# Cosine scores of an attention step on 8 cores: f32 products over 16 rows in place of stacked bf16 parts

## The chip, the cores and the metric

The kernel runs on the eight cores of one Trainium2 chip; each core takes two of the sixteen sequences and holds all weights. There is no exchange between cores. The metric is the device time in microseconds of the slowest core. The engines are called by the names of the profile: PE (TensorE), DVE (VectorE), ACT (ScalarE), POOL (GpSimd) and SP (SyncE, which issues the DMAs here).

## What is computed

A sequence of 512 tokens with 256 features passes a layer norm, a Mamba block with a state of 16, a mixture of 8 experts, a feed-forward step, an attention step and the feed-forward step once more, each with a residual. The change concerns the attention step, of which this is the core:

```
q, k = l2norm(q per head), l2norm(k per head)      # 16 heads of 16 features
cos = einsum('bhsd,bhtd->bhst', q, k)
g_dist = arccos(clip(cos, -1 + 1e-7, 1 - 1e-7))
score = (1 + g_dist) ** -3.2
n_r, n_c = score.sum(-1), score.sum(-2)
k_tilde = score / n_r[..., :, None] / n_c[..., None, :]
out = (k_tilde / k_tilde.sum(-1, keepdims=True)) @ v
```

The derivative of arccos grows without bound near 1, so `cos` is wanted with the accuracy of f32.

## The kernel before

The program has three blocks with a barrier between them: the Mamba part of the first sequence, the Mamba part of the second beside the experts of the first, and a last block with everything else. The change touches the last block alone. Its work is listed in one order, made by `attention_order` (L229): each engine runs the steps that name it, in that order, and engines meet only at semaphores. `beside` (L145) merges two lists of steps in proportion to weights given by hand, so a changed weight or count of steps shifts where all the steps of the two lists fall with regard to one another.

The steps of the attention, for sequence `q`, are `t_stats` and `t_ln` (layer norm and transposes), `t_qkv` (projection of 128 tokens; POOL squares q and k), `t_squares` (DVE sums the squares of a head into `ss`), `t_norm` (ACT turns `ss` into inverse norms by a log and an exponential, DVE multiplies q and k with them) and `t_turn` (PE transposes q and k into a PSUM bank pair). In the kernel before, DVE splits the transposed values in `t_turn` (L814) into three bf16 parts (`qk_part`), SP spills these to DRAM (`spill`, L509), waits for that, and loads them back as stacks (`stack`, L515): for 8 heads at a time, each of 8 pairs of parts fills 16 of the 128 rows, in 16 DMAs, so that one bf16 product over 128 rows (`t_make`, L1324) adds up the 8 partial products. The stacks of heads 8 to 15 of a sequence go into the same tiles, after the products of the first 8.

Heads are worked in groups of four, two sequences by four groups. A group takes 16 `t_make` steps: PE makes the scores of 128 keys by 512 queries in one of two banks of `pa`, DVE clamps them into `score` (L831; a step that begins a group also waits on `pv_mm`, that is on the values product of two groups before, whose scores lay in the same half of `score`). Then ACT takes two logs per head (`t_log`); their difference is formed by POOL for even heads and by DVE for odd ones (`t_diff`; the log of the head after next waits for it). Per half group follow `t_tanh`, `t_atan`, `t_log1` and `t_weigh` on ACT, with tables loaded between the kinds. DVE sums the finished scores (`t_sum`) and scales the values (`t_keys`), PE multiplies them (`t_values`), transposes (`t_o_turn`) and DVE divides (`t_o_norm`). The products of the next group stand beside the ACT steps of the present one. The experts (`up`, `silu`, `down`, `mix`), the two feed-forward steps (`ffn_...`) and the qkv steps of the second sequence are merged into the same order; SP's `w_1_load` and `w_2_load` bring the experts' weights, and SP runs its steps in order as well, the spill and the stacks among them.

Of the kernel before, what the change touches and what calls it, by code (L numbers as in the profile page):

```python
# [52 lines left out]
PARTS = 3  # L53
PAIRS = ((0, 0), (0, 1), (1, 0), (0, 2), (1, 1), (2, 0), (1, 2), (2, 1))
# [168 lines left out]
def qkv_steps(q):  # L223
    s = [(2, ("t_stats", q)), (3, ("t_ln", q))] + [x for j in range(J + 1) for x in ([(2, ("t_qkv", q, j))] if j < J else []) + ([(1, ("t_squares", q, j - 1))] if j else [])]
    s += [(2, ("t_norm", q)), (3, ("t_turn", q, 0)), (3, ("t_turn", q, 1)), (0, ("spill", q))]
    return s


def attention_order():  # L229
# [14 lines left out]
    def group(g):  # L244
# [18 lines left out]
        if g % 2 == 0 and g + 2 < groups and g != NG - 2:  # L263
            s += [(0, ("stack", (g + 2) // 2))]
# [6 lines left out]
    order += [("stack", 0)] + [x for _, x in take(30)]  # L271
# [7 lines left out]
    order += [x for _, x in s[cut:max(cut, made)]] + [("stack", NG // 2)]  # L279
    order += beside(s[max(cut, made):], [(8, ("brought",))] + heads(NG))  # L280
# [12 lines left out]
def program(nc, io):  # L293
# [4 lines left out]

    parts_dram = nc.dram_tensor("qk_parts", (NB, P, PARTS, 2 * KD, T), BF16, kind="Internal").ap()

    with ExitStack() as whole:
# [42 lines left out]
        qkp = sb("qk_part", [PARTS, 2 * KD, T], BF16)  # L344
# [21 lines left out]
        class QkvScratch:  # L366


            def __init__(self, flat, nt, bank, turn_bank):
                at = J * D  # L370
                self.vt = flat[:, 0:at].rearrange("p (j d) -> p j d", d=D)
                self.qk = flat[:, at:at + J * 2 * D].rearrange("p (j c) -> p j c", j=J)
                at += J * 2 * D
                self.sq = flat[:, at:at + 4 * D].rearrange("p (b c) -> p b c", b=2)
                self.rest = flat[:, at:at + 2 * T].rearrange("p (c t) -> p c t", t=T)
# [49 lines left out]
        qk_ready = sem("qk_ready"); qk_turned = sem("qk_turned"); qkt_taken = sem("qkt_taken"); parts_ready = sem("parts_ready")  # L425
        spilled = sem("spilled"); stack_loaded = sem("stack_loaded")
# [46 lines left out]
        def block_of(order, mamba=None, moe=None, direct=False, ffn=(), qkv=(), att=None, starts=False):  # L473
# [3 lines left out]
            with nc.Block() as block:  # L477

                @block.sync
                def _(sp):  # L480
# [28 lines left out]
                    def spill(q):  # L509

                        sp.wait_ge(parts_ready, 2 * (q + 1))
                        sp.dma_start(parts_dram[q], qkp[:]).then_inc(spilled, 16)
                        sp.wait_ge(spilled, 16 * (q + 1))

                    def stack(i):  # L515

                        if i:

                            sp.wait_ge(s_mm, i * HC * J)
                        src = parts_dram[i // 2].rearrange("(h d) a c t -> a c d h t", d=DH)  # L520
                        for n, (a, b) in enumerate(PAIRS):
                            rows = slice(n * DH, (n + 1) * DH)
                            sp.dma_start(att["q_stack"][rows], src[a, i % 2]).then_inc(stack_loaded, 16)
                            sp.dma_start(att["k_stack"][rows], src[b, KD + i % 2]).then_inc(stack_loaded, 16)

                    run(order, w_1_load=w_1_load, w_2_load=w_2_load, spill=spill, stack=stack)
# [9 lines left out]
                def _(dve):  # L536
# [277 lines left out]
                    def t_turn(q, k):  # L814

                        w, i = qkv[q], 2 * q + k
                        part = lambda n: qkp[:, n, 2 * k:2 * k + 2]
                        dve.wait_ge(qk_turned, i + 1)
                        if q:

                            dve.wait_ge(spilled, 16 * q)
                        chq.step(dve.tensor_copy(part(0), w.bank))
                        dve.tensor_tensor(w.rest, w.bank, part(0), ALU.subtract).then_inc(qkt_taken, 1)
                        dve.wait_ge(qkt_taken, i + 1)
                        chq.step(dve.tensor_copy(part(1), w.rest))
                        dve.tensor_tensor(part(2), w.rest, part(1), ALU.subtract).then_inc(parts_ready, 1)
                        if k == 0:
                            dve.wait_ge(parts_ready, i + 1)
# [616 lines left out]
```

## Time and profile before

| | us |
|---|---|
| median of 3 timed runs | 1120.27 |
| lowest and highest | 1119.14, 1128.71 |
| span of the profiled execution (slowest core) | 1118.1 |
| spans of the eight cores | 1112.1 to 1118.1 |
| busy in it: PE, DVE, ACT, POOL | 651.1, 786.2, 604.4, 236.4 |

The span is the time from the first to the last instruction in one profiled execution; what lies around it is not in the trace, and no time other than the span stands there for that execution. The median of the timed runs is 2.2 us above the span. The last block runs from about 453 us to the end. PE's busy times are modelled and hold the latency of a product, so the pace of products is read from their starts. An f32 product is two records on PE, a bf16 product or an f32 transpose one.

### The profile page before, as it was taken

The page shows a single profiled execution, that of the slowest core. Times are in us where ns is not written, and L with a number is a line of the kernel's source. Part 1 is how long each engine was busy: PE and PEld are TensorE (multiplying, and loading weights), DVE is VectorE, ACT ScalarE, POOL GpSimd, SP SyncE. Part 2 cuts the span into 40 slices and gives each one's busy share as a digit, 9 for nine tenths or more (in the row PEclk, how much of TensorE's full clock was granted, in tenths as well). Part 3 has the DMA queues.
Part 4 walks back from the last instruction along what each step waited for, and adds up shares of the span by engine and source line. Part 5 has one row for each costly group of instructions (what it writes and reads, how often), then busy time and mean ns, then how long its engine had stood idle before and what let it go on. Part 6 is the DMA issues. An engine that isn't in the chain of part 4 may idle for free.

```text
span 1118.1 us, 6195 instructions; the slowest of 8 cores (1112.1 to 1118.1 us)
## 1 busy us (share of the span) xinstructions
PE 651.1 (58%) x2072; PEld 352.2 (32%) x2072; DVE 786.2 (70%) x862; ACT 604.4 (54%) x450; POOL 236.4 (21%) x96
## 2 busy tenths in 40 slices
PE   4711111369988862699986777857152535455277
PEld 2200000234654442447652443433110212123044
DVE  4699999778999998443644467686975686583432
ACT  1752222037655530112112798894979999999400
POOL 0225555202255443000101103031112030311000
PEclk9755555678999986689997898978565668688579
DMA  8000000020212000201174061000350070000000
GB/s 250 1 0 0 0 0 0 1 76 19 64 50 76 19 1 0 76 2 55 38 121 105 19 76 19 0 1 0 83 50 0 8 68 0 0 1 19 0 1 19
DMA packets 18287, 36.76 MB, mean 33 GB/s; under 512 B 2104, under 2 KB 12864, under 8 KB 17872
## 3 DMA queue, kind: packets, MB, share of 16 engines
q1 hardware_dynamic: 18256, 36.38, 15.3%
q8 instruction: 16, 0.26, 0.1%
q14 instruction: 15, 0.12, 0.0%
HBM read 32.17 MB, written 4.19 MB: 33 GB/s over the span
## 4 chain that ended last, share of the span: by engine, by line
ACT 21%; PE 17%; DVE 12%; issue 6%; DMA 2%; POOL 1%; SPq 1%; DVEq 0%; ACTq 0%
ACT score L1081 4%; ACT score L1076 4%; PE pb L1245 3%; ACT score L1071 3%; ACT score L1086 3%; ACT log_m L1060 3%; DVE n_c L851 2%; ACT L97 2%; PE pb L1257 2%; PE pb L1273 2%; DVE score L837 2%; DMA w<-in_w 1%; POOL score L1127 1%; ACT score L1062 1%; PE pa L1283 1%
## 5 line engine op out<-in xcount | busy, mean ns | idle before, releaser
L1003 ACT ACTIVATE decay<-delta_dx,neg_a 128x511 f32<-128x511 f32 x128 | 81.8, 709 | 136.1 <-DVE state L647 133.6
L1127 POOL TENSOR_TENSOR score<-score,log_m 128x2048 f32<-128x2048 f32 x16 | 73.1, 4566 | 364.1 <-ACT score L1062 364.1
L647 DVE TENSOR_TENSOR_SCAN state<-decay,state 128x2048 f32<-128x2048 f32 x32 | 143.7, 4491 | 1.1
L1245 PE MATMUL pb<-mt,w 128*128 128x512 f32 x256 | 122.4, 614 | 9.9 <-DMA w<-in_w 9.9
L1257 PE MATMUL pb<-w,h 128*128 128x256 f32 x512 | 124.2, 401 | 5.7 <-issue 5.7
L1342 PE MATMUL pb<-score,v_n 128*32 128x512 f32 x256 | 46.2, 887 | 124.6 <-DVE v_n L864 124.6
L1257 PEld LDWEIGHTS pb<-w,h 128*128 128x128 f32 x512 | 103.9, 203 | 28.7 <-issue 14.1
L97 ACT ACT_TABLE_LOAD x58 | 74.4, 1283 | 67.8 <-PEq L441 66.2
L1114 POOL TENSOR_TENSOR y<-y,state 128x1024 f32<-128x1024 f32 x30 | 71.0, 2366 | 132.7 <-DVE state L647 132.7
L851 DVE TENSOR_REDUCE n_c<-score 128x4 f32<-128x2048 f32 x32 | 71.6, 2279 | 35.8 <-ACT score L1086 35.8
L837 DVE TENSOR_SCALAR score<-pa 128x512 f32<-128x512 f32 x128 | 81.0, 683 | 10.9 <-PE pa L1331 9.4
L1111 POOL TENSOR_TENSOR y<-y,state 128x1024 f32<-128x1024 f32 x30 | 70.8, 2359 | 70.5 <-DVE state L654 69.4
L1060 ACT ACTIVATE log_m<-score 128x2048 f32<-128x2048 f32 x32 | 60.8, 1900 | 45.4 <-DVE score L837 26.1
L1189 PE MATMUL pa<-bc,pick 96*128 96x512 bf16 x32 | 16.4, 513 | 117.3 <-DVE state L654 117.3
L1331 PE MATMUL pa<-q_stack,k_stack 128*128 128x512 bf16 x128 | 53.6, 456 | 47.1 <-DVE score L837 47.1
L641 DVE TENSOR_TENSOR state<-delta_dx,pa 128x2048 f32<-128x2048 f32 x32 | 73.0, 2282 | 3.2 <-POOL y L1114 3.2
L654 DVE TENSOR_TENSOR state<-state,pa 128x2048 f32<-128x2048 f32 x32 | 73.0, 2280 | 0.6
L1245 PEld LDWEIGHTS pb<-mt,w 128*128 128x128 f32 x256 | 50.1, 198 | 59.5 <-issue 47.5
L1062 ACT ACTIVATE score<-score 128x2048 f32<-128x2048 f32 x32 | 61.1, 1910 | 1.0
L1342 PEld LDWEIGHTS pb<-score,v_n 128*32 128x32 f32 x256 | 10.1, 155 | 156.7 <-DVE v_n L864 128.5
L1081 ACT ACTIVATE score<-score,acos_bias 128x4096 f32<-128x4096 f32 x16 | 58.5, 3700 | 0.1
L1071 ACT ACTIVATE score<-score 128x4096 f32<-128x4096 f32 x16 | 57.1, 3610 | 2.3 <-DVE score L844 2.2
(201 smaller groups left out, 1107.2 us busy)
## 6 DMA issues: line engine op xcount, KB each, us to landing
w<-in_w SPq DMA_DIRECT2D x32, 512.0 KB, 3.5
q_stack<-qk_parts SPq DMA_DIRECT2D x32, 128.0 KB, 8.3
k_stack<-qk_parts SPq DMA_DIRECT2D x32, 128.0 KB, 8.9
qk_parts<-qk_part SPq DMA_DIRECT2D x2, 1536.0 KB, 5.5
xa<-in_x SPq DMA_DIRECT2D x2, 512.0 KB, 3.4
w_in<-in_w_in SPq DMA_DIRECT2D x1, 1024.0 KB, 7.7
out<-x_res SPq DMA_DIRECT2D x2, 512.0 KB, 2.9
w_gate<-in_w_gate SPq DMA_DIRECT2D x1, 768.0 KB
```

The costliest lines, as they stand in the source:

```text
L97: self.act.preload_act_table_set(name)
L641: dve.tensor_tensor(state[:, n % 2], dx, pa[:, 0:1, :].to_broadcast([P, C, T]), ALU.mult).then_inc(u_done, 1)
L647: dve.tensor_tensor_scan(out=flat, data0=decay[:, n % 2].rearrange("p c t -> p (c t)"), data1=flat, initial=0.0, op0=ALU.mult, op1=ALU.add ...
L837: dve.tensor_scalar(att["score"][:, g % 2, h % HG, t], pa[:, i % 2], -1.0 + 1e-7, 1.0 - 1e-7, ALU.max, ALU.min).then_inc(cos_ready, 1)
L851: cht.inc(dve.tensor_reduce(att["n_c"][:, hh], att["score"][:, g % 2, hh], AX.X, ALU.add))
L1003: last = act.activation(decay[:, n % 2, c, 1:], delta[:, c, 1:], ACT.Exp, scale=neg_a[:, c, n:n + 1])
L1060: act.activation(att["log_m"][:, h % 2], s, ACT.Ln, scale=-1.0, bias=1.0).then_inc(logm_done, 1)
L1071: act.activation(pair(g, hf), pair(g, hf), ACT.Tanh, scale=0.25).then_inc(tanh_done, 1)
L1081: act.activation(pair(g, hf), pair(g, hf), ACT.Ln, scale=-2.0, bias=acos_bias[:, 0:1]).then_inc(log1_done, 1)
L1127: pool.tensor_tensor(s, s, att["log_m"][:, h % 2], ALU.subtract).then_inc(diff_pool, 1)
L1245: last = pe.matmul(bank, w_1[:, e % 2, k, f * P:(f + 1) * P], mt[:, k], start=k == 0, stop=k == KD - 1)
L1257: last = pe.matmul(pd[:, j // 2, (j % 2) * D:(j % 2 + 1) * D], h1[:, e % 2, f, j * P:(j + 1) * P], w_2[:, e % 2, f, :], start=f == 0, stop ...
```

## The change

The transposed q and k stay in f32 in one tile, `qk_t`, for each sequence. A head's 16 features must begin at a multiple of 32 rows to be an operand, so every 128 columns are transposed twice: once as they are (even heads then begin at rows 0, 32, 64, 96) and once from 16 columns further (odd heads). `t_turn` becomes four steps of 8 transposes and one DVE copy, in place of two steps of 8 transposes and four DVE operations. `t_make` multiplies over the 16 rows of a head, in f32. The spill, the stacks and their DRAM tensor are gone, and with them 66 of SP's 122 rows. The weights of the steps in the order change with it: the `t_turn` steps count 2 each where they counted 3, and the filler `brought`, which kept the first products of the second sequence behind the stack load, counts 2 where it counted 8. Two wait conditions follow: the products of a sequence wait for its four copies, and for nothing of SP.

```diff
+TILES = 2 * KD * 2
+def head_rows(h, which):
+    return (h // HC % KD * 2 + which) * 2 + h % 2, h % HC // 2 * 32
 def qkv_steps(q):
-    s += [(2, ("t_norm", q)), (3, ("t_turn", q, 0)), (3, ("t_turn", q, 1)), (0, ("spill", q))]
+    s += [(2, ("t_norm", q))] + [(2, ("t_turn", q, i)) for i in range(TILES // 2)]
 def attention_order():
-        if g % 2 == 0 and g + 2 < groups and g != NG - 2:
-            s += [(0, ("stack", (g + 2) // 2))]
-    order += [("stack", 0)] + [x for _, x in take(30)]
+    order += [x for _, x in take(30)]
-    order += [x for _, x in s[cut:max(cut, made)]] + [("stack", NG // 2)]
-    order += beside(s[max(cut, made):], [(8, ("brought",))] + heads(NG))
+    order += [x for _, x in s[cut:max(cut, made)]]
+    order += beside(s[max(cut, made):], [(2, ("brought",))] + heads(NG))
 # DVE
-                    def t_turn(q, k):
-                        w, i = qkv[q], 2 * q + k
-                        part = lambda n: qkp[:, n, 2 * k:2 * k + 2]
-                        dve.wait_ge(qk_turned, i + 1)
-                        if q:
-                            dve.wait_ge(spilled, 16 * q)
-                        chq.step(dve.tensor_copy(part(0), w.bank))
-                        dve.tensor_tensor(w.rest, w.bank, part(0), ALU.subtract).then_inc(qkt_taken, 1)
-                        dve.wait_ge(qkt_taken, i + 1)
-                        chq.step(dve.tensor_copy(part(1), w.rest))
-                        dve.tensor_tensor(part(2), w.rest, part(1), ALU.subtract).then_inc(parts_ready, 1)
+                    def t_turn(q, i):
+                        dve.wait_ge(qk_turned, q * TILES // 2 + i + 1)
+                        dve.tensor_copy(att["qk_t"][:, q, 2 * i:2 * i + 2], qkv[q].bank).then_inc(qkt_taken, 1)
 # PE
-                    def t_turn(q, k):
-                        w, i = qkv[q], 2 * q + k
+                    def t_turn(q, i):
+                        w = qkv[q]
                         pe.wait_ge(qk_ready, q + 1)
-                        if k:
-                            pe.wait_ge(qkt_taken, i)
-                        for c in range(2):
-                            a = (2 * k + c) * P
+                        if i:
+                            pe.wait_ge(qkt_taken, q * TILES // 2 + i)
+                        for odd in range(2):
+                            a = i % 2 * D + i // 2 * P + odd * DH
                             for j in range(J):
-                                last = pe.transpose(w.bank[:, c, j * P:(j + 1) * P], w.qk[:, j, a:a + P], ident[:])
+                                last = pe.transpose(w.bank[:, odd, j * P:(j + 1) * P], w.qk_flat[:, j * 2 * D + a:j * 2 * D + a + P], ident[:])
 def t_make(h, t):
-                        if h % HC == 0 and t == 0:
-                            pe.wait_ge(stack_loaded, 2 * len(PAIRS) * 16 * (h // HC + 1))
+                        if h % H == 0 and t == 0:
+                            pe.wait_ge(qkt_taken, (h // H + 1) * TILES // 2)
                         if i >= 2:
                             pe.wait_ge(cos_ready, i - 1)
-                        pe.matmul(pa[:, i % 2], att["k_stack"][:, h % HC, t * P:(t + 1) * P], att["q_stack"][:, h % HC],
-                                  start=True, stop=True).then_inc(s_mm, 1)
+                        (qt, r), (kt, _) = head_rows(h, 0), head_rows(h, 1)
+                        q_t, k_t = (att["qk_t"][r:r + DH, h // H, x] for x in (qt, kt))
+                        pe.matmul(pa[:, i % 2], k_t[:, t * P:(t + 1) * P], q_t, start=True, stop=True).then_inc(s_mm, 1)
```

The new order moves instructions at several places; two carry terms of the prediction. The first is on DVE, at the keys of the third group (the last copy to `v_n`) and what follows: `score<-pa` is the clamp of a `t_make` step, `score<-score,log_m` a `t_diff`, `o_t<-pb` the copy of `t_o_turn`. Before:

```order
L858 RECIPROCAL n_c<-n_c 128x8
L861 TENSOR_TENSOR v_n<-val,n_c 128x8x16
L864 COPY v_n<-n_c 128x8
L844 TENSOR_TENSOR score<-score,log_m 128x2048 x2
L870 COPY o_t<-pb 128x512
L837 TENSOR_SCALAR score<-pa 128x512
```

And now:

```order
L827 RECIPROCAL n_c<-n_c 128x8
L830 TENSOR_TENSOR v_n<-val,n_c 128x8x16
L833 COPY v_n<-n_c 128x8
L806 TENSOR_SCALAR score<-pa 128x512 x3
L813 TENSOR_TENSOR score<-score,log_m 128x2048
L806 TENSOR_SCALAR score<-pa 128x512
L813 TENSOR_TENSOR score<-score,log_m 128x2048
L806 TENSOR_SCALAR score<-pa 128x512 x2
L839 COPY o_t<-pb 128x512
```

Three clamps of head 16, the first head of the second sequence, moved ahead of the difference of head 13, and one more ahead of that of head 15; before, both differences came first. On PE the values product of the third group stands behind the first of these products and ahead of the second.

The second place is on ACT, in the third group: `score<-score 128x4096` is first `t_tanh` (twice), then `t_atan`, `ss` the two operations of `t_norm` of the second sequence, `score<-score,acos_bias` is `t_log1`. Before:

```order
L97 ACT_TABLE_LOAD
L1071 ACTIVATE score<-score 128x4096 x2
L1076 ACTIVATE score<-score 128x4096 x2
L97 ACT_TABLE_LOAD
L1049 ACTIVATE ss<-ss 128x128
L1050 ACTIVATE ss<-ss,norm_bias 128x128
L1081 ACTIVATE score<-score,acos_bias 128x4096 x2
```

And now:

```order
L102 ACT_TABLE_LOAD
L1040 ACTIVATE score<-score 128x4096 x2
L1045 ACTIVATE score<-score 128x4096
L102 ACT_TABLE_LOAD
L1018 ACTIVATE ss<-ss 128x128
L1019 ACTIVATE ss<-ss,norm_bias 128x128
L102 ACT_TABLE_LOAD
L1045 ACTIVATE score<-score 128x4096
L102 ACT_TABLE_LOAD
L1050 ACTIVATE score<-score,acos_bias 128x4096 x2
```

`t_norm` moved between the two halves of `t_atan`, and a table load stands on each side of the second half. In the second group, likewise, the `ffn_silu` of the first sequence's second feed-forward stage moved from between the two halves of `t_atan` to ahead of both. From the fifth group on the order of every engine is as it was.

## Rows read from the trace of the kernel before

**Rows 1.** The page: busy time by engine, its share of the span, instructions.
```profile
PE 651.1 (58%) x2072; PEld 352.2 (32%) x2072; DVE 786.2 (70%) x862; ACT 604.4 (54%) x450; POOL 236.4 (21%) x96
```

**Rows 2.** Stretches: length; PE, PEld, DVE, ACT, POOL busy; clock; DMA share; GB/s.
```profile
580.00:600.00 20.00, 10.09 (x28) 5.63 (x27) 3.22 (x6) 0.57 (x1) 0.00 (x0) 0.74 0.90 160
...
870.00:895.00 25.00, 14.51 (x42) 8.00 (x42) 17.62 (x31) 24.97 (x8) 0.00 (x0) 0.66 0.06 12
```

**Rows 3.** Timeline of SP's queue around the first spill.
```profile
565.23 0.33 SPq L512 DMA_DIRECT2D qk_parts<-qk_part  x1
...
578.30 0.43 SPq L502 DMA_DIRECT2D w<-in_w  x1
```

**Rows 4.** Timeline of PE from there to the end of the first 16 scores.
```profile
562.54 7.07 PE L1257 MATMUL pb<-w,h 128*128 128x256 f32 x32
569.45 7.03 PE L1245 MATMUL pb<-mt,w 128*128 128x512 f32 x16
576.31 7.07 PE L1257 MATMUL pb<-w,h 128*128 128x256 f32 x32
593.29 8.90 PE L1245 MATMUL pb<-mt,w 128*128 128x512 f32 x16 [9.91 <-DMA w<-in_w]
...
603.75 0.60 PE L1331 MATMUL pa<-q_stack,k_stack 128*128 128x512 bf16 x2
...
613.30 7.35 PE L1257 MATMUL pb<-w,h 128*128 128x256 f32 x24
```

**Rows 5.** Groups by line, shapes apart: transposes of `t_turn`, first sequence.
```profile
L1320 PE MATMUL pa<-ident,score 128*128 128x128 f32 x16 | 2.1, 274 | 1.2 <-DVE score L823 1.2
```

**Rows 6.** Timeline of DVE: first and last of four steps of a `t_turn`.
```profile
555.58 1.22 DVE L822 CAST qk_part<-pa 128x1024 bf16<-128x1024 f32 x1
...
558.82 1.23 DVE L826 TENSOR_TENSOR qk_part<-score,qk_part 128x1024 bf16<-128x1024 f32 x1
```

**Rows 7.** Groups by line: DVE's clamp (busy us, mean ns, idle before).
```profile
L837 DVE TENSOR_SCALAR score<-pa 128x512 f32<-128x512 f32 x128 | 81.0, 683 | 10.9 <-PE pa L1331 9.4
```

**Rows 8.** `dt_proj`: weight loads (ns min/median/max), ACT behind it, PE, stretches (as rows 2).
```profile
L1173 PEld LDWEIGHTS pb<-dtr,w_dt x16: 182/306/333, 37.1 to 259.1; 16*128 16x128 f32 x16
...
40.88 0.69 ACT L975 ACTIVATE delta_dx<-pb,vec 128x512 f32<-128x512 f32 x1 [0.44 <-PE pb L1173]
...
42.59 0.69 ACT L975 ACTIVATE delta_dx<-pb,vec 128x512 f32<-128x512 f32 x1 [0.44 <-PE pb L1173]
...
256.37 4.67 PE L1173 MATMUL pb<-dtr,w_dt 16*128 16x512 f32 x8 [0.68 <-ACT dtr L970]
...
40.00:45.00 5.00, 5.00 (x6) 1.62 (x6) 1.97 (x4) 3.67 (x7) 1.50 (x1) 0.50 0.00 0
255.00:260.00 5.00, 4.32 (x10) 1.55 (x8) 4.66 (x12) 3.06 (x6) 5.00 (x4) 0.90 0.00 0
260.00:264.00 4.00, 4.00 (x9) 1.56 (x8) 2.81 (x5) 3.97 (x6) 1.53 (x1) 0.50 0.00 0
```

**Rows 9.** Timeline of ACT: `ffn_silu` in the second group.
```profile
710.20 2.76 ACT L1038 ACTIVATE h<-h 128x3072 f32<-128x3072 f32 x1 [3.12 <-DVE h L760]
```

**Rows 10.** Timeline of ACT: the arctans and `ss` in the third group.
```profile
761.34 7.11 ACT L1076 ACTIVATE score<-score 128x4096 f32<-128x4096 f32 x2
768.47 1.28 ACT L97 ACT_TABLE_LOAD   x1
782.96 0.31 ACT L1049 ACTIVATE ss<-ss 128x128 f32<-128x128 f32 x1 [13.21 <-DVE ss L808]
```

**Rows 11.** Timelines: ACT's last log of the fourth group, PE's values product ahead.
```profile
817.29 1.91 ACT L1060 ACTIVATE log_m<-score 128x2048 f32<-128x2048 f32 x1 [7.09 <-DVE score L844]
...
815.06 5.44 PE L1342 MATMUL pb<-score,v_n 128*32 128x512 f32 x32 [20.85 <-DVE v_n L864]
```

**Rows 12.** Timeline of DVE: the first sums behind the fifth and seventh groups.
```profile
895.93 4.48 DVE L851 TENSOR_REDUCE n_c<-score 128x4 f32<-128x2048 f32 x2 [0.17 <-ACT score L1086]
...
995.02 4.48 DVE L851 TENSOR_REDUCE n_c<-score 128x4 f32<-128x2048 f32 x2 [0.57 <-ACT score L1086]
```

More of the change, by code:

```diff
@@ L49 @@
 Q_SHIFT = 2.0 ** 30
-PARTS = 3
-PAIRS = ((0, 0), (0, 1), (1, 0), (0, 2), (1, 1), (2, 0), (1, 2), (2, 1))
+TILES = 2 * KD * 2
+def head_rows(h, which):
+    return (h // HC % KD * 2 + which) * 2 + h % 2, h % HC // 2 * 32
 LN_EXP, SILU, ATAN = "natural_log_exp_and_others", "silu_and_others", "sigmoid_and_others"
@@ L297, in program @@
     out_dram = io["out"].rearrange("b (j p) d -> b p j d", p=P)
-    parts_dram = nc.dram_tensor("qk_parts", (NB, P, PARTS, 2 * KD, T), BF16, kind="Internal").ap()
     with ExitStack() as whole:
@@ L343, in program @@
         val = sb("val", [NB, J, D])
-        qkp = sb("qk_part", [PARTS, 2 * KD, T], BF16)
         h1_flat = h1[:].rearrange("p e f t -> p (e f t)")
@@ L371, in __init__ @@
                 self.vt = flat[:, 0:at].rearrange("p (j d) -> p j d", d=D)
+                self.qk_flat = flat[:, at:at + J * 2 * D + DH]
                 self.qk = flat[:, at:at + J * 2 * D].rearrange("p (j c) -> p j c", j=J)
@@ L374, in __init__ @@
                 self.sq = flat[:, at:at + 4 * D].rearrange("p (b c) -> p b c", b=2)
-                self.rest = flat[:, at:at + 2 * T].rearrange("p (c t) -> p c t", t=T)
                 self.nt, self.bank, self.turn_bank = nt, bank, turn_bank
@@ L424, in program @@
         ss_ready = sem("ss_ready"); rn_ready = sem("rn_ready")
-        qk_ready = sem("qk_ready"); qk_turned = sem("qk_turned"); qkt_taken = sem("qkt_taken"); parts_ready = sem("parts_ready")
-        spilled = sem("spilled"); stack_loaded = sem("stack_loaded")
+        qk_ready = sem("qk_ready"); qk_turned = sem("qk_turned"); qkt_taken = sem("qkt_taken")
         s_mm = sem("s_mm"); cos_ready = sem("cos_ready")
@@ L507, in w_2_load @@
                         sp.dma_start(w_2[:, e % 2], io["w_2"][:, e]).then_inc(w_2_loaded[e % 2], 16)
[L509 to L526, printed above, removed]
+                    run(order, w_1_load=w_1_load, w_2_load=w_2_load)
                     if att:
@@ L812, in t_norm @@
                                           ALU.mult).then_inc(qk_ready, 1)
-                    def t_turn(q, k):
-                        w, i = qkv[q], 2 * q + k
-                        part = lambda n: qkp[:, n, 2 * k:2 * k + 2]
-                        dve.wait_ge(qk_turned, i + 1)
-                        if q:
-                            dve.wait_ge(spilled, 16 * q)
-                        chq.step(dve.tensor_copy(part(0), w.bank))
-                        dve.tensor_tensor(w.rest, w.bank, part(0), ALU.subtract).then_inc(qkt_taken, 1)
-                        dve.wait_ge(qkt_taken, i + 1)
-                        chq.step(dve.tensor_copy(part(1), w.rest))
-                        dve.tensor_tensor(part(2), w.rest, part(1), ALU.subtract).then_inc(parts_ready, 1)
-                        if k == 0:
-                            dve.wait_ge(parts_ready, i + 1)
+                    def t_turn(q, i):
+                        dve.wait_ge(qk_turned, q * TILES // 2 + i + 1)
+                        dve.tensor_copy(att["qk_t"][:, q, 2 * i:2 * i + 2], qkv[q].bank).then_inc(qkt_taken, 1)
                     def t_make(h, t):
@@ L1379, in program @@
             "log_m": sb("log_m", [2, J, T]),
-            "q_stack": sb("q_stack", [HC, T], BF16),
-            "k_stack": sb("k_stack", [HC, T], BF16),
+            "qk_t": sb("qk_t", [NB, TILES, T]),
             "n_c": sb("n_c", [HG, J]),
```

## The prediction

> **What bounds the kernel now.** I read the page first: no engine is full over the span (PE 58%, DVE 70%, ACT 54%) [rows 1], so the change has to be placed stage by stage. It touches the third block alone (from about 453 us). Two stretches by window show what holds that block [rows 2]: at 580 to 600 us PE is busy 10.09 of 20 us while the DMA engines are at 0.90, and at 870 to 895 ACT is busy 24.97 of 25. So early in the block PE is waited for, late in it ACT. Between them, the timelines show ACT sent waiting by others at a few points, and these points decide the sum.
>
> The early hole comes from the spill. SP issues it at 565.23, and only behind it and the sixteen stack loads, at 578.30, the weights of the sixth expert [rows 3]. PE has finished by 583.38 (576.31 + 7.07) and starts again at 593.29, an idle time of 9.91, and the 16 products behind it take 8.90 us [rows 4]; the full-clock 16-fold row of the same kind is 7.03 [rows 4], so 1.87 more is lost.
>
> **What goes, part by part.** Without spill and stacks, that weight request waits only for the up-products of the expert two before, which PE had done at 562.5 (the next kind of product starts at 562.54 [rows 4]). Even with the 15 us from issue to use that it had beside the stack loads it lands near 577.5, in front of 583.38. Saved: 9.91 + 1.87 = 11.8. PE gets 16 more transposes per sequence; the present 16 of the first sequence are busy 2.1 us [rows 5], so +2.1. Net -9.7, and on the path, as PE is the bound up to there. DVE loses four steps per half (558.82 + 1.23 - 555.58 = 4.47, twice per sequence) and gets four copies of the 1.22 that its first step takes [rows 6]: 8.9 becomes 4.9. In the first sequence PE covers that; in the second DVE is late, so it counts below.
>
> **The price of a score product.** Before, a make (my word for one `t_make` step) is one bf16 record, and DVE's clamp of its bank, 0.683 mean, paces the makes [rows 7]: 16 pass from 603.75 to 613.30, 9.55 us [rows 4]. The new one is f32 over 16 rows. The trace has that form: `dt_proj`, 16x512 f32, two records per product. ACT, waiting for each, starts every 1.71 us (40.88 to 42.59) [rows 8]. That is at a granted clock of 0.50 [rows 8], the 1.2 GHz level. At 2.4 GHz it would be 0.86, as the 128-row f32 row confirms (8 products of 512 columns, two records each, 7.03 us [rows 4]). So 1.71 or 0.86, both above the clamp's pitch of about 0.65: PE, not DVE, sets the pace of consecutive makes.
>
> Which clock? In 40 to 45 us PE is busy 5.00 of 5.00 us, nearly all by these 16-row products, and the clock stays at 0.50; the second four begin at 256.37 at full clock (0.90 from 255 to 260 means that it fell near 259) and take 4.67 us, as three at 0.86 and one at 1.71 would with their latency; after 260, with PE busy 4.00 of 4.00, the clock reads 0.50 [rows 8]. So I take long runs of makes at 1.71 after some 2.6 us at 0.86, and makes mixed with 128-row products nearer 0.86.
>
> One rule of the Trainium skill speaks against the change (TensorE: Matmul & The Clock Gate, "Part 3: Packing small matmuls"): a weight load passes under a running matmul of small tiles only where the row groups differ, and eight successive makes here use the same rows. By it each make would show its two weight loads as well. The trace disagrees as far as it goes: the pitch of 1.71 has no room for them. It stays as a rival.
>
> **The sum, in order of time** (low at full clock throughout, high at half throughout).
>
> 1. First 16 makes: three at 0.86, thirteen at 1.71 = 24.8 in place of 9.55, so +15.3; with the -9.7 ahead of them +5.6. Low: 13.8 is +4.2, and the products behind would take 24/32 of 7.07 instead of 7.35 at full clock, 2 less, so -7.4. High: 27.4, so +8.2. The cover that hid a make was DVE's clamp; it is gone.
>
> 2. Second group of heads. The plan now puts `ffn_silu` ahead of both arctans, where one arctan (half of 7.11 [rows 10]) used to fill the wait for the gates, which even so was 3.12 [rows 9]: +3.6. Seven makes stand ahead of the last gate, each 0.65 dearer at full clock, 4.5; 2 of it I set off against waits that PE has for clamps there. +6. Low 3.6; at half clock 7 x 1.43 = 10, high 13.6.
>
> 3. Third group, beside the second sequence's qkv. ACT waits 13.21 for `ss` [rows 10], so delays ahead of it cost nothing until `ss` itself is late. Twelve makes lie on the DVE and PE chain to `ss`: 12 x 0.2 = 2.5 if only the gap to the clamp shows, 12 x 1.05 = 12.6 at half clock; I take 6, as they stand among 128-row products. Then the new order (the second order place there): `ss` comes between the two arctan halves, so after it follow a table load, an arctan half and a table load that were done before, 1.28 + 3.56 (half of 7.11 [rows 10]) + 1.28 = 6.1. DVE's shorter turn gives back 4.0 at most. +8; low 4.5, high 18.7 without that return.
>
> 4. The last log of the fourth group. ACT waited 7.09 and began at 817.29 [rows 11], when DVE had done its subtraction right behind the keys. Now three makes of head 16 stand ahead of that subtraction in DVE's queue (the first order place in the section on the change). The first needs `pv_mm`, that is the values product: 815.06 + 5.44 = 820.50 [rows 11]. The second and third need PE behind it: two makes, 3.42, and a clamp, 0.68: 824.6. So 9.7 later at half clock, 8 at full (1.72). +9. Queued behind the waiting make: the subtraction, and so the log, the tanh and all later ACT work.
>
> 5. Groups five to seven. The order is unchanged, only the pace is not. DVE reaches the next sums with 0.17 to spare in the fifth group and 0.57 in the seventh [rows 12]. Fourteen of 16 makes (two banks are filled ahead) at 1.71 - 0.65 = 1.06 are +14.8 per group at half clock, 2.9 at full. Less the slack: some 14.6, 5 (a longer wait and a gap in ACT's work lie in the sixth), 12.8: 32 at half; 5 at full. The window there shows 0.66 [rows 2], a third of it at full clock: 32 x 2/3 + 5/3 = 23; I take 22. Groups four and eight add nothing: the makes of the fourth end in time, the eighth has none.
>
> Sum: 5.6 + 6 + 8 + 9 + 22 = +50.6. Low: -7.4 + 3.6 + 4.5 + 8 + 5 = +13.7. High: 8.2 + 13.6 + 18.7 + 9.7 + 32 = +82. The sum stands on the profiled span of 1118.1; the median of the timed runs is 2.2 above it, and I carry that along: 1118.1 + 2.2 + 50.6 = **1171 us**, ends 1134 and 1202.
>
> **Rivals.** (a) Full clock everywhere, since PE now has more work: 1134. For it, PE's windows rise; against it, [rows 8], where PE had nothing but such work and stayed at 0.50. (b) Half clock wherever makes are: 1202. (c) Not slower: the makes overlap. Heads lie at rows 0, 32, 64 and 96; if PE ran products of different rows beside one another, or the two records of one product partly at once, a make would fall to the clamp's pitch of 0.65 and the price of a make would go: -9.7 and -2.1 (the products behind the first 16 makes at full clock), then from the order alone +3.6, +2.1 (6.1 - 4.0) and +6 (the values product and a clamp), together -0.1, about 1120. It decides once a make's pitch is under 0.68. Against it: head h and h+1 share their rows, so eight makes in a row cannot pair, and only two banks are free.
> The Trainium skill (TensorE: Matmul & The Clock Gate, the table of "Why this matters for your kernels") promises such concurrency to slices at different multiples of 32 rows; no run here shows it. (d) Weight loads exposed: two records' loads of about 0.31 us per make (median of `dt_proj`'s [rows 8]); on the 13 + 42 makes that pace the path, +34: 1205.
>
> **How the numbers follow.** Forecast 0.53, (a) 0.20, (b) 0.14, (c) 0.08, (d) 0.05. The range goes from a little below (a) to the end of (b): 1130 to 1204. Faster by over 1% (about what a measurement of this kernel tells from no change): 0.03, the part of (c) in which the freed DVE time also pays. Within 1%: 0.09, the rest of (c) and the lower edge of (a). Slower: 0.88.
>
> **What the profile after would show.** PE without the hole at 583 to 593. The score products as x256 records, the first run of 16 lasting over 20 us at a granted clock of 0.5; under 15 us would prove (a) or (c). ACT waiting over 10 us for DVE's subtraction at the last log of the fourth group (7.09 now), and waiting for it again in groups five to seven. If ACT is still full (24.97 of 25 [rows 2]) from the fifth group on, term 5 is wrong; if the first 16 makes pass in 10 us, the price of a make is.

## The result, and the profile after

The changed kernel takes 1219.60 us in the median of three runs (1210.76 to 1252.16), the kernel before 1120.27; the ratio is 1.083 with a 95% interval of 1.072 to 1.095. The forecast was 1171 with a range to 1204: the direction was right, the size too small by half. Ratios leave out runs in which the cores of one die showed a lower clock than the other's. The slowest of eight cores also varies by some 10 us between the runs that are left, while the quickest core of a run repeats within about 4: 1108.5 to 1112.5 us over all the runs of the kernel before that stand beside the experiments, 1201.2 to 1202.1 after. Small differences are read from the quickest core below, and said to be.

The profiled execution after took 1210.76 us, with a span of 1209.0. The page, as [rows 1]:

```profile
PE 797.5 (66%) x2232; PEld 403.3 (33%) x2232; DVE 783.0 (65%) x854; ACT 607.8 (50%) x452; POOL 235.7 (19%) x96
```

DVE and ACT do nearly the same work as before (786.2 and 604.4 [rows 1]) in a longer span; PE has 146 us more. Groups by line with shapes apart, for the new products, and DVE's clamp (busy us, mean ns, idle before it), as [rows 7]:

```profile
L1302 PE MATMUL pa<-qk_t 16*128 16x512 f32 x256 | 178.5, 854 | 19.8 <-DVE score L806 18.3 <-DVE qk_t L798 1.3
L806 DVE TENSOR_SCALAR score<-pa 128x512 f32<-128x512 f32 x128 | 87.7, 689 | 97.4 <-PE pa L1302 92.1 <-PE pb L1312 5.1
```

The clamp waited 9.4 us in all for the products; now 92.1. That is the change of bound in one row. Timeline of PE at the first 16 makes, as [rows 4]:

```profile
588.18 7.03 PE L1214 MATMUL pb<-mt,w 128*128 128x512 f32 x16
595.05 1.89 PE L1226 MATMUL pb<-w,h 128*128 128x256 f32 x8
596.87 24.61 PE L1302 MATMUL pa<-qk_t 16*128 16x512 f32 x32
```

The hole of 9.91 us is gone: the sixth expert starts without a gap. The makes take 24.61 us. Stretches (length; PE, PEld, DVE, ACT, POOL busy; clock; DMA share; GB/s), as [rows 2]: ahead of the makes, in them, and two late in the block:

```profile
578.00:598.00 20.00, 20.00 (x68) 12.46 (x67) 7.00 (x11) 3.19 (x2) 0.00 (x0) 1.00 0.26 77
598.00:620.00 22.00, 22.00 (x29) 7.80 (x29) 9.87 (x15) 14.56 (x9) 4.50 (x1) 0.54 0.01 2
919.00:944.00 25.00, 19.27 (x31) 7.96 (x32) 12.42 (x20) 24.97 (x8) 0.00 (x0) 0.53 0.00 0
944.00:969.00 25.00, 13.57 (x27) 6.71 (x25) 15.79 (x19) 12.36 (x8) 4.50 (x1) 0.64 0.00 0
```

PE is busy for all of 598 to 620, and the granted clock reads 0.54 there, nearly all of it the 1.2 GHz level. The work that filled ACT from 870 to 895 before (24.97 of 25 [rows 2]) lies at 919 to 944 now and fills it as well; the 25 us behind it, where the next logs lie, are busy 12.36. So the prediction's sign for a wrong term 5 (ACT still full) was set at a stretch that could not show the loss.

What ACT waits for tells where the time went. Its longer waits for DVE on which the account below rests, in order (timeline of ACT: the last log of the first group, `f_rstd` among the second group's logs, the last log of the third, `ss`, the last log of the fourth, `f_rstd` and the last log of the sixth, the last log of the eighth):

```profile
636.18 1.91 ACT L1029 ACTIVATE log_m<-score 128x2048 f32<-128x2048 f32 x1 [14.80 <-DVE score L813]
...
698.41 0.30 ACT L118 ACTIVATE f_rstd<-f_mv,eps 128x4 f32<-128x4 f32 x1 [9.60 <-DVE f_mv L112]
...
777.18 1.91 ACT L1029 ACTIVATE log_m<-score 128x2048 f32<-128x2048 f32 x1 [6.71 <-DVE score L813]
...
817.95 0.31 ACT L1018 ACTIVATE ss<-ss 128x128 f32<-128x128 f32 x1 [23.16 <-DVE ss L790]
...
866.39 1.91 ACT L1029 ACTIVATE log_m<-score 128x2048 f32<-128x2048 f32 x1 [14.84 <-DVE score L813]
...
960.15 0.30 ACT L118 ACTIVATE f_rstd<-f_mv,eps 128x4 f32<-128x4 f32 x1 [11.71 <-DVE f_mv L112]
...
981.34 1.91 ACT L1029 ACTIVATE log_m<-score 128x2048 f32<-128x2048 f32 x1 [8.38 <-DVE score L813]
...
1100.95 1.91 ACT L1029 ACTIVATE log_m<-score 128x2048 f32<-128x2048 f32 x1 [12.12 <-DVE score L813]
```

Set against the same instructions of the kernel before (its slowest core against this one), the lateness grows so: last log of the first group +6.7 (629.50 to 636.18), `f_rstd` among the second group's logs +12.7, first log1 of the second group +20.3 (719.21 to 739.51), `ss` +35.0 ([rows 10]), log1 of the third group +41.3 (783.61 to 824.94), last log of the fourth +49.1 ([rows 11]), last log of the sixth +69.4 (911.95 to 981.34), gates among the seventh group's logs +78.1 (955.67 to 1033.78), last log of the eighth +90.3; the spans differ by 90.9, those of the quickest cores by 89. As in the prediction, what is lost beside a group's ACT work, up to the next group's last log, is called that group's loss.

### The profile page after: what moved, and what is told of

Same layout as the page of the kernel before. It is cut to its first block, busy times and chain, and to the rows that moved or that the text cites. A ratio compares the mean times of both kernels' runs of the same rounds, so it can differ in the third digit from the quotient of the medians.

```text
span 1209.0 us, 6442 instructions; the slowest of 8 cores (1201.2 to 1209.0 us)
## 1 busy us (share of the span) xinstructions
PE 797.5 (66%) x2232; PEld 403.3 (33%) x2232; DVE 783.0 (65%) x854; ACT 607.8 (50%) x452; POOL 235.7 (19%) x96
## 3 DMA queue, kind: packets, MB, share of 16 engines
HBM read 23.79 MB, written 1.05 MB: 21 GB/s over the span
## 4 chain that ended last, share of the span: by engine, by line
PE 37%; DVE 13%; ACT 7%; issue 4%; POOL 0%; DVEq 0%; ACTq 0%
PE pa L1302 11%; DVE n_c L820 5%; PE pb L1214 4%; PE pb L1226 4%; PE pb L1252 3%; PE pb L1242 3%; PE pb L1312 2%; ACT log_m L1029 1%; DVE score L813 1%; PE pb L1259 1%; ACT score L1050 1%; ACT score L1045 1%; PE pa L1252 1%; PE pb L1331 1%; ACT score L1031 1%
## 5 line engine op out<-in xcount | busy, mean ns | idle before, releaser
L1302 PE MATMUL pa<-qk_t 16*128 16x512 f32 x256 | 178.5, 854 | 19.8 <-DVE score L806 18.3
L806 DVE TENSOR_SCALAR score<-pa 128x512 f32<-128x512 f32 x128 | 87.7, 689 | 97.4 <-PE pa L1302 92.1
L1312 PE MATMUL pb<-score,v_n 128*32 128x512 f32 x256 | 42.9, 830 | 111.1 <-DVE v_n L833 111.1
L1302 PEld LDWEIGHTS pa<-qk_t 16*128 16x128 f32 x256 | 57.3, 247 | 122.8 <-DVE score L806 67.4
```

The source lines that it names most:

```text
L806: dve.tensor_scalar(att["score"][:, g % 2, h % HG, t], pa[:, i % 2], -1.0 + 1e-7, 1.0 - 1e-7, ALU.max, ALU.min).then_inc(cos_ready, 1)
L1302: pe.matmul(pa[:, i % 2], k_t[:, t * P:(t + 1) * P], q_t, start=True, stop=True).then_inc(s_mm, 1)
L1312: last = pe.matmul(pv[a:a + VW], att["v_n"][:, hh, t, :], att["score"][:, g % 2, hh, t], start=t == 0, stop=t == J - 1)
```

## The experiments

Theory: the price of a make (a two-record product at the 1.2 GHz level, 1.71 us) is most of it, the order of the steps the rest, and the hole at the spill a gain of about 10. Rivals: the records or the rows matter and not the clock; weight loads are exposed; the order is the larger part; products of different rows overlap.

**Four parts taken apart.** The order of the kernel before, with the new products:

```diff
-    s += [(2, ("t_norm", q))] + [(2, ("t_turn", q, i)) for i in range(TILES // 2)]
+    s += [(2, ("t_norm", q))] + [(3 if i % 2 == 0 else 0, ("t_turn", q, i)) for i in range(TILES // 2)]
-    order += beside(s[max(cut, made):], [(2, ("brought",))] + heads(NG))
+    order += beside(s[max(cut, made):], [(8, ("brought",))] + heads(NG))
```

> The changed kernel with all other steps in the order of the kernel before (the four t_turn steps weigh 3, 0, 3, 0 and the filler 8 again); the products stay f32 over 16 rows. My theory is that the price of a make (1.71 us at the 1.2 GHz level) is most of the loss and the order about 18 us of it: ffn_silu ahead of both arctans 3.6, the arctan half and two table loads behind ss 6.1, three makes ahead of the subtraction 8. So about 1201 us (1195 to 1209), with ACT's wait for the last log of the fourth group back near 8 us from 14.84. If the order is the larger part of the second to fourth terms (36.5 us in all), 1183 or less. If the order only moves waits about, 1215 to 1222.

Measured: 1194.14 us, ratio to the kernel before 1.066 (1.060 to 1.072); quickest core 1176 to 1179, 24 below the changed kernel's. More than expected, far from all of it.

All 128 rows:

```diff
-                        q_t, k_t = (att["qk_t"][r:r + DH, h // H, x] for x in (qt, kt))
+                        q_t, k_t = (att["qk_t"][:, h // H, x] for x in (qt, kt))
```

> The changed kernel with each score product over all 128 rows of the transposed tile in place of a head's 16 (the scores are then those of all heads of the tile added up; form, count and place of everything else stay). Two records per product as before. If the clock is the price, the granted clock stays near 1.0 in runs of makes, the pitch of makes falls from 1.71 to 0.86, the first 16 take 14 us and not 24.6, and groups five to seven lose about 5 us to the kernel before and not 41: about 1154 us (1145 to 1165). If the two records per product are the price whatever the clock, or if PE is not what paces groups five to seven, over 1200. If the rows change nothing in the clock, 1219.

Measured: 1130.69 us in its lowest run (no ratio is on record), quickest core 1120.0 to 1121.6 in five of six runs: 80 below the changed kernel's, and lower than expected. PE and the stretch, on the quickest core (columns as above):

```profile
588.77 15.24 PE L1302 MATMUL pa<-qk_t 128*128 128x512 f32 x32
```

```profile
589.00:603.00 14.00, 14.00 (x31) 4.36 (x30) 9.68 (x14) 9.59 (x6) 4.54 (x1) 1.00 0.07 28
```

Same records, columns, order and places; the clock is 1.00 where it was 0.54, and 16 makes take 15.24 us and not 24.61. Quickest core against quickest core, this run is 6.0 ahead of the kernel before at the last log of the first group, 9.8 behind at log1 of the third, and 10.0 behind at the last logs of the fourth and of the eighth. So it loses 16, of which the run below with both edits keeps 3, and in groups five to seven, where 5 were expected and the changed kernel loses 41, it loses nothing. The price of a make is the clock. Two records are not free, though: the run with one record over 128 rows (below) has its quickest core 8 lower.

One record:

```diff
-            "qk_t": sb("qk_t", [NB, TILES, T]),
+            "qk_t": sb("qk_t", [NB, TILES, T], BF16),
```

> The changed kernel with the transposed q and k kept in bf16 (their lower parts are left out), so a make is one record over 16 rows in place of two. If a record costs 0.43 at full clock and 0.86 at the 1.2 GHz level, consecutive makes at the low clock have a pitch of 0.86, the first 16 take 13 to 14 us, and the whole 1150 to 1160 us, about as much as full clock with two records. If two weight loads of 0.3 us were what a make showed, the pitch is 1.15 or more and the time about 1180. If the clock holds with one record, the clamp paces the makes again (0.65) and the time is 1125 to 1140.

Measured: 1140.51 us, ratio 1.015 (1.012 to 1.019). The premise was wrong: a record of bf16 at the low clock takes less than the 0.86 that I took (two lie within 1.21 below), so the clamp paces the makes again. Timeline of PE on the slowest core:

```profile
603.15 1.21 PE L1302 MATMUL pa<-qk_t 16*128 16x512 bf16 x2 [0.17 <-DVE score L806]
604.54 1.22 PE L1302 MATMUL pa<-qk_t 16*128 16x512 bf16 x2 [0.17 <-DVE score L806]
```

Two makes start every 1.39 us, with PE waiting for DVE: 0.70 for one, the clamp's pace, at a granted clock of 0.58 from 599 to 607.5.

Neighbours at different rows:

```diff
+def place(h, t):
+    return h // HG * HG * J + h % 2 * 2 * J + 2 * t + h % HG // 2
-    heads = lambda g: [(0.4, ("t_make", g * HG + hh, t)) for hh in range(HG) for t in range(J)] if g < groups else []
+    heads = lambda g: [(0.4, ("t_make", g * HG + hh, t)) for o in range(2) for t in range(J) for hh in (o, o + 2)] if g < groups else []
```

and `place(h, t)` where a semaphore or a bank counted `h * J + t`.

> The changed kernel with the makes of a group taken in another sequence: heads 0 and 2 in turn, then 1 and 3, so that neighbouring makes lie at different rows (0 and 32, or 64 and 96). If products at different rows run beside one another, the pitch of makes falls from 1.71 to 0.86 or less, the first 16 take 14 us or less, and the whole 1125 to 1160 us. If weight loads were exposed between makes of the same rows, the pitch falls a little, by about 0.3 per record at most. My theory is that they do not overlap: first 16 makes 24 to 25 us, the whole within 6 us of 1219.

Measured: 1195.70 us, ratio 1.065 (1.061 to 1.068); quickest core 1184 to 1188, against 1201. My theory of no overlap falls. Timeline of DVE in the first makes, quickest core:

```profile
599.72 0.69 DVE L810 TENSOR_SCALAR score<-pa 128x512 f32<-128x512 f32 x1 [1.29 <-PE pa L1306]
600.58 0.69 DVE L810 TENSOR_SCALAR score<-pa 128x512 f32<-128x512 f32 x1 [0.17 <-PE pa L1306]
602.57 0.69 DVE L810 TENSOR_SCALAR score<-pa 128x512 f32<-128x512 f32 x1 [1.29 <-PE pa L1306]
```

Two results come 0.86 us apart, then DVE waits: a pair takes 2.85 us, where two makes one behind the other took 3.42, and the granted clock is 0.50 as before. So products at rows 0 and 32 do run side by side, as the Trainium skill has it (TensorE: Matmul & The Clock Gate, "Part 3: Packing small matmuls"); with two banks the next pair can only start when the clamps have freed them, which by the rows is what holds it, though no run had more banks. The changed kernel has one such place in its first 16 makes: the ninth, the first at rows 32, is clamped 1.15 us behind the eighth (608.42, 609.57), its neighbours 1.71 apart.

**Sums and singles.** One record over 128 rows, both of the edits above:

> The changed kernel with q and k kept in bf16 and each score product over all 128 rows (the scores are those of all heads of the tile added up), so a make is one record as in the kernel before and only the order and the missing spill are left of the change. Theory: the order costs 18 to 25 us (the run with the order of before gave back 25), the hole at the spill gives 10 to 12, so 1126 to 1136 us; and if two records at full clock are nearly free, within 6 us of the f32 product over 128 rows (1130.7 in its fastest run). If the price of a make is the only loss, 1105 to 1112.

Measured: ratio 1.003 (0.999 to 1.008), lowest 1127.16, quickest core 1112 to 1114: within 2 or 3 of the kernel before. Order and hole nearly cancel when a make costs what it did. One record over 16 rows stands 13 above it, although the clamp paces it; two waits show there that this run has not, for `t_rstd` (3.79) and the last log of the eighth group (7.09).

The kernel before, without its hole:

```diff
+    order.remove(("w_1_load", 5))
+    order.insert(order.index(("spill", 0)), ("w_1_load", 5))
```

> The kernel before with one line of its order moved: SP asks for the sixth expert's first weights ahead of the first spill and not behind the stacks. Nothing else changes. Theory: PE's hole of 9.9 us at that expert goes and, as PE sets the pace there, the end comes 9 to 12 us earlier: 1108 to 1112 us. Rival: the transfer of the weights pushes spill and stacks back, the first makes wait for the stacks in place of the weights, and nothing is gained: 1118 to 1122.

Measured: ratio 0.997 (0.994 to 1.001), lowest 1115.76; quickest core 1102 to 1105, 7 below. Less than expected: a DMA wait of 3.68 us on the slowest core (2.64 on the quickest) is left at the downs behind, for the fifth expert's second weights, which SP asks for behind the stacks.

Both edits, 128 rows and the order of before:

> The changed kernel with both edits, products over all 128 rows (scores of all heads of the tile added up) and the order of the kernel before. If the clock of the makes and the order are separate losses, their gains add: 1130.7 - 25 = 1105 us (1102 to 1112), that is the kernel before without its hole. If both undo the same lateness, about 1125 to 1131.

Measured: lowest 1115.44 us (no ratio is on record; 1102 to 1112 was expected), quickest core 1103.6 to 1106.0. The order gave 16 on the quickest core here, and 24 with slow makes: the gains do not quite add, but the two edits together take away all of the loss and leave the kernel before less its hole.

The filler alone:

> The changed kernel with the filler ahead of the second sequence's makes at its old weight of 8, nothing else: the three makes of head 16 stand behind the last subtraction of the fourth group again, ffn_silu and ss stay where the change put them. Theory: the fourth term alone goes, 8 us: about 1212 us (1208 to 1214), with ACT's wait for that log back from 14.8 to about 7. If most of the order's loss (25 us) lay in these three makes, 1195 to 1203.

Measured: 1211.99 us, ratio 1.077 (1.070 to 1.084); quickest core 1195 to 1199, 5 below. ACT's waits for the last logs of the fourth and fifth groups (timeline of ACT, quickest core of the profile):

```profile
853.03 1.91 ACT L1029 ACTIVATE log_m<-score 128x2048 f32<-128x2048 f32 x1 [7.09 <-DVE score L813]
907.34 1.91 ACT L1029 ACTIVATE log_m<-score 128x2048 f32<-128x2048 f32 x1 [7.09 <-DVE score L813]
```

The wait of 14.84 is 7.09 again, but the next group's last log, which did not wait in the changed kernel, now waits 7.09: the three makes have to pass before or behind it. What the place costs at its own row is not what the kernel pays for it.

**The place that was missed.** Two steps moved back:

```diff
+    for x, y in ((("t_ln", 1), ("t_diff", 9)), (("t_qkv", 1, 0), ("t_diff", 11))):
+        order.remove(x)
+        order.insert(order.index(y) + 1, x)
```

> The changed kernel with two steps moved back to where they stood before: t_ln of the second sequence behind the subtractions of heads 8 and 9, its first projection behind those of heads 10 and 11. Theory: this is the order place that the prediction missed. In the changed kernel the log of head 11 waits 6.7 us for a subtraction that stands behind t_ln in DVE's queue, and the subtraction of head 11, late by that, stands ahead of the second projection's copy and so of ss. ACT's wait ahead of that log falls below 2 us, ss comes 5 to 9 us earlier and the end with it: 1202 to 1207 us against 1210.8 in the changed kernel's best run. Rival: ss is set by the makes alone (twelve at 1.71 us), then ss and the end move by less than 2 us.

Measured: ratio 1.084 (1.078 to 1.091), lowest 1210.47; quickest core 1195.5 to 1198, 5 below. ACT, quickest core:

```profile
768.78 1.91 ACT L1032 ACTIVATE log_m<-score 128x2048 f32<-128x2048 f32 x1 [1.70 <-DVE score L816]
```

The log's wait fell from 6.7 to 1.7 and `ss` came 5.1 earlier than in the changed kernel. The runs' times do not show it (1202 to 1207 was expected), the quickest cores do.

`t_norm` alone:

```diff
+    order.remove(("t_norm", 1))
+    order.insert(order.index(("t_atan", 2, 1)) + 1, ("t_norm", 1))
```

> The changed kernel with t_norm of the second sequence moved back behind the second half of the third group's arctan, nothing else. Theory: that half and the two table loads around it (6.2 us) run again in ACT's wait of 23 us for ss, and log1 of the third group, and all behind it, comes 6 us earlier: about 1205 us. Rival: as with the three makes of head 16, what is gained there is given back in the fifth group, where the makes set the pace: the end moves by 3 us or less.

Measured: ratio 1.080 (1.075 to 1.086), lowest 1205.66; quickest core 1195.4 to 1196.3, 6 below. Log1 of the third group came 6.1 earlier; 3.4 of it was left at the last log of the eighth, 5.7 at the end.

**Together.** Pairs and the order of before:

> Both edits at once on the changed kernel: makes of heads at different rows in turn, and all other steps in the order of the kernel before. Theory: the pairs take off part of the price of a make and the order stands beside it, so the gains add: 1195.4 - 25 = 1170 us (1166 to 1176). If the order's cost was itself a consequence of slow makes, less: 1178 to 1190.

Measured: 1166.54 us, ratio 1.037 (1.034 to 1.040); quickest core 1150.3 to 1153.6, some 50 below the changed kernel's. That is more than the pairs (15) and the order (24) gave alone, and the f32 products over 16 rows are still slower than the stacks.

A second request ahead of the stacks, on the kernel before:

```diff
+    order.remove(("w_1_load", 5))
+    order.insert(order.index(("spill", 0)), ("w_1_load", 5))
+    order.remove(("w_2_load", 4))
+    order.insert(order.index(("stack", 0)), ("w_2_load", 4))
```

> The kernel before with two weight requests moved in SP's order: the sixth expert's first weights ahead of the first spill, as in the earlier run, and the fifth expert's second weights between spill and stacks. Theory: in the earlier run a hole of 3.7 us was left where PE waited for those second weights, and 1.8 us more at the low clock behind it; both go, so quickest core 5 us below that run's 1103.5 and 12 us below the kernel before (1110): 1098. Rival: the stacks now land too late and the first makes wait in place of the downs, within 2 us of the earlier run.

Measured: 1114.29 us, ratio 0.990 (0.988 to 0.993), the fastest version of all; quickest core 1099.4 to 1101.7, 10 below the kernel before. Timeline of PE, quickest core:

```profile
576.54 7.03 PE L1249 MATMUL pb<-mt,w 128*128 128x512 f32 x16
583.41 1.89 PE L1261 MATMUL pb<-w,h 128*128 128x256 f32 x8
585.53 0.61 PE L1335 MATMUL pa<-q_stack,k_stack 128*128 128x512 bf16 x2 [0.24 <-DMA k_stack<-qk_parts]
```

No hole at the experts, and 0.24 us at the stacks. What the change gained by dropping the spill is had by two lines of SP's order.

## Why the forecast was too low

1. **First 16 makes: right.** 24.61 us against 24.8. The way to them gained less than the 9.7 of the sum: PE began them 6.9 earlier (603.75 [rows 4] to 596.87; 7.4 on the quickest cores). It ended them 8.1 late; at ACT's last log that is +6.7, against +5.6.

2. **Between, the first group: left out.** ACT waits 9.60 for `f_rstd` there and the lateness grows by 6.0. No term stood for it. The makes stand among the last expert's products there, at full clock (1.00 from 660 to 674, PE busy 14.00 of 14). The downs behind end at 689.60 (673.83 + 15.77) where they ended at 677.55 (668.89 + 8.66), 12.1 later, and the statistics wait for them. With 128 rows, in the same order and with two records, the lateness grows by 0.2 here, so neither the order nor the second record is the price. Timelines of PE, before, after, and with 128 rows (quickest core):

```profile
668.89 8.66 PE L1257 MATMUL pb<-w,h 128*128 128x256 f32 x32 [5.27 <-issue]
```

```profile
621.41 8.26 PE L1226 MATMUL pb<-w,h 128*128 128x256 f32 x24
...
673.83 15.77 PE L1226 MATMUL pb<-w,h 128*128 128x256 f32 x64
```

```profile
603.85 5.34 PE L1226 MATMUL pb<-w,h 128*128 128x256 f32 x24
...
651.13 13.98 PE L1226 MATMUL pb<-w,h 128*128 128x256 f32 x64
```

From 621.41 to 689.60 PE takes 68.2 us; with 128 rows, from 603.85 to 665.11, 61.3. Of the 6.9 between them, 2.9 and 1.8 lie in the rows shown. They are products over 128 rows that run at a lower clock behind makes over 16 (0.62 from 621 to 629 and 0.89 from 674 to 690, where the run with 128 rows has 1.00). About 2 is left for the changes of rows (last section).

3. **Second group: right.** +7.6 against +6 (+4.9 on the quickest cores).

4. **Third group: wrong, +21.0 against +8.** The arctan half and its two table loads came as worked out (41.3 - 35.0 = 6.3). The rest, 14.7 ahead of and at `ss`, I had at 6 less 4 returned, and two things were missed. One is an order place: I compared the order at the keys and at the arctans, not at the layer norm. There DVE had the subtraction first, then `t_ln`; now it stands behind. Timelines of DVE, before (L844, then `h` by L120) and after (`h` by L125, `mt`, then L813):

```profile
744.47 2.26 DVE L844 TENSOR_TENSOR score<-score,log_m 128x2048 f32<-128x2048 f32 x1
746.64 5.60 DVE L120 TENSOR_SCALAR h<-x_res,t_mv,t_rstd 128x256 f32<-128x256 f32 x4
```

```profile
770.50 1.38 DVE L125 TENSOR_SCALAR h<-x_res,t_mv,t_rstd 128x256 f32<-128x256 f32 x4 [0.60 <-ACT t_rstd L119]
773.67 1.23 DVE L772 COPY mt<-pb 128x1024 f32<-128x1024 f32 x1 [1.78 <-PE pb L134]
774.81 2.28 DVE L813 TENSOR_TENSOR score<-score,log_m 128x2048 f32<-128x2048 f32 x1
...
781.07 5.21 DVE L813 TENSOR_TENSOR score<-score,log_m 128x2048 f32<-128x2048 f32 x1 [2.21 <-ACT score L1031]
786.20 0.68 DVE L777 TENSOR_TENSOR h<-pb,b_qkv 128x512 f32<-128x512 f32 x1
```

The log between the two subtractions waits 6.71, and the second one, late by that, keeps the copy of the second projection (786.20) and so the makes and `ss`. Undone alone it gave back 5.1 at `ss`. The other goes with the 16 rows of the makes: with 128 rows in the same order this part is 7.3 and not 14.7 (17.2 on the quickest cores). How much of that is the clock, as in step 6, was not taken apart. The 4.0 returned by DVE's shorter turn is not to be seen.

5. **Last log of the fourth group: right at its place, not at the end.** +7.8 against +9, but undoing it gave 5, since the wait comes back a group later.

6. **Groups five to seven: wrong, +41.2 against 22.** The step that failed is, in term 5, the weight of two thirds at the low clock, taken from the mean clock of a stretch of the kernel before (0.66 [rows 2]). That stretch holds PE's idle time and products over 128 rows too. The same ACT work after, 919 to 944, reads 0.53 (above), and within makes the pace is that of the low clock. DVE's clamps in the fifth group:

```profile
931.05 0.69 DVE L806 TENSOR_SCALAR score<-pa 128x512 f32<-128x512 f32 x1 [1.02 <-PE pa L1302]
932.76 0.69 DVE L806 TENSOR_SCALAR score<-pa 128x512 f32<-128x512 f32 x1 [1.01 <-PE pa L1302]
```

So it goes in the runs of the fifth and the sixth group. At 1.71 the estimate was 14.6 + 5 + 12.8 = 32.4; measured are 20.3, 8.7 and 12.2. That the seventh fits is in part luck: the slack of 0.57 that the prediction read there leaves 14.2 of 14.8 (its 12.8 and its 5 have no rows), and after the change the group's makes follow at 0.86 to 1.05 in three places (from 1061.53, 1068.91 and 1078.80), while four products of the feed-forward step between them take 3.54 and 3.78 us at the lower clock (0.78 from 1060 to 1072). In the fifth, ACT waits 11.71 for `f_rstd`, and DVE's sums begin at 960.03 where they began at 895.93 [rows 12]: 15.0 beyond the 49.1, as worked out. They used to lie beside ACT's weighing and now stand behind it, and the scalings between them are slower. DVE before, DVE after, and POOL after:

```profile
900.68 0.29 DVE L861 TENSOR_TENSOR v_n<-val,n_c 128x128 f32<-128x128 f32 x1
...
905.71 2.54 DVE L861 TENSOR_TENSOR v_n<-val,n_c 128x128 f32<-128x128 f32 x1
```

```profile
960.03 4.45 DVE L820 TENSOR_REDUCE n_c<-score 128x4 f32<-128x2048 f32 x2
...
964.75 4.41 DVE L830 TENSOR_TENSOR v_n<-val,n_c 128x128 f32<-128x128 f32 x1
...
973.89 3.78 DVE L830 TENSOR_TENSOR v_n<-val,n_c 128x128 f32<-128x128 f32 x1
```

```profile
964.50 4.51 POOL L1096 TENSOR_TENSOR score<-score,log_m 128x2048 f32<-128x2048 f32 x1 [46.27 <-ACT score L1031]
973.03 4.50 POOL L1096 TENSOR_TENSOR score<-score,log_m 128x2048 f32<-128x2048 f32 x1 [4.02 <-ACT score L1031]
```

Both scalings (`v_n<-val,n_c`) end when POOL's subtraction ends; before, the first ran ahead of it in 0.29 us and the second took 2.54, so this is 5.4 more, which with 15.0 makes 20.4, the 20.3 measured. It agrees with the Trainium skill (SBUF — State Buffer, "Summary: rules for kernel authors"), by which a VectorE operation with two SBUF inputs waits for a GpSimd operation that reads SBUF and was issued first; no run moved the subtraction to test it. What the sixth group loses above the 5 was not traced.

The sum: 6.7 + 6.0 + 7.6 + 21.0 + 7.8 + 41.2 = 90.3, of 90.9 in the spans.

Of the rivals, (b), half clock wherever makes are, came nearest: it holds in long runs of makes, not everywhere among 128-row products (1.00 in step 2), and was still too low for the reasons in 2, 4 and 6. The premise of (a) fails. With 128 rows the clock is full in runs of makes and the kernel takes 1130.69, near its 1134, but that is luck: on the quickest core that run loses 13.6 from log1 of the second group to log1 of the third, where (a) had 4.5, 0.2 at the fourth group's last log, where it had 8, and nothing in groups five to seven, where it had 5. (c) was half right: rows 0 and 32 do overlap, but the kernel as changed never puts them side by side within a head. (d) falls: eight makes of the same rows follow each other at 1.71, which two records fill. What stays open: why the order costs 24 with slow makes, 16 with quick ones and some 35 beside the pairs. The singles on the quickest core (5, 5 and 6, and some 3.5 for the arctan behind `ffn_silu`, not tried alone) come to some 19.

## What to carry to other kernels

When an operand's rows shrink, look up the clock inside a run of such products and price them at that level; the mean clock of a stretch with idle time is no price. Compare the new order at every place where two lists are merged, on each engine's queue, not only where the change looks large; a wait undone at one place may come back at the next if the same chain paces both. And before a transfer is removed at a price elsewhere, see whether its harm is only what is queued behind it.

## What the runs showed of the hardware that was not expected

A change between products over 16 rows and over 128 costs PE about 0.2 us each time, even at full clock (both stretches below read 1.00). After, groups of two makes and of eight 128-row products in turn:

```profile
652.81 1.98 PE L1302 MATMUL pa<-qk_t 16*128 16x512 f32 x4
654.72 1.99 PE L1226 MATMUL pb<-w,h 128*128 128x256 f32 x8
656.65 1.98 PE L1302 MATMUL pa<-qk_t 16*128 16x512 f32 x4
```

Each starts 1.91 to 1.93 us behind the one before. With 128 rows throughout, the same instructions:

```profile
634.43 1.88 PE L1302 MATMUL pa<-qk_t 128*128 128x512 f32 x4
636.15 1.89 PE L1226 MATMUL pb<-w,h 128*128 128x256 f32 x8
637.87 1.88 PE L1302 MATMUL pa<-qk_t 128*128 128x512 f32 x4
```

1.72 us each. The Trainium skill says that a change of tiling mode drains the engine (TensorEngine Tiling (Array Packing), "Key Properties"). The 0.2 us agree with such a drain; no run shows that it is one.
